# A two-layer graph kernel: masks of three groups read twice instead of sharing bytes with others

**Profiler page.** One profiled execution on the slowest core, in us unless ns is written; L12 is line 12 of the kernel. 1 busy time (PEld: TensorE's weight loads), 2 busy tenths in 40 slices (PEclk: granted clock), 3 DMA queues, 4 the chain that ended last, 5 costly groups with the idle time before them and its releaser, 6 DMA issues.

```text
span 447.1 us, 10561 instructions
## 1 busy us (share of the span) xinstructions
PE 392.3 (88%) x3978; PEld 319.5 (71%) x3978; DVE 330.3 (74%) x770; ACT 233.4 (52%) x376; POOL 120.4 (27%) x124
## 2 busy tenths in 40 slices
PE   3876667379989999989789689799999999999997
PEld 3776557279979999988779679699954455545576
DVE  6999999998879999999999999999546631101111
ACT  4867465266778888877578568687402000000000
POOL 4868773942101001226325432401001000000000
PEclk9997999779999999999999999999999999999999
DMA  8545534358698686876677587576000010000000
GB/s 283 170 136 189 189 103 151 126 188 277 231 337 312 226 280 248 284 268 240 194 239 275 188 278 264 190 248 240 0 0 1 0 49 23 1 23 23 25 25 23
DMA packets 22039, 73.19 MB, mean 164 GB/s; under 512 B 2688, under 2 KB 3584, under 8 KB 21888
## 3 DMA queue, kind: packets, MB, share of 16 engines
q1 hardware_dynamic: 21456, 71.51, 47.2%
q0 software_dynamic: 272, 1.33, 0.8%
q10 hardware_dynamic: 288, 0.07, 0.1%
HBM read 70.78 MB, written 2.11 MB: 163 GB/s over the span
## 4 chain that ended last, share of the span: by engine, by line
PE 54%; DVE 30%; issue 6%; ACT 4%; DMA 4%; DVEq 1%; POOL 0%; ACTq 0%; SPq 0%
PE aux L1030 25%; DVE key L663 14%; PE acc L947 12%; PE acc L951 6%; PE acc L949 6%; DVE pos L684 5%; DMA raw<-adj_dram 3%; DVE neg L691 3%; ACT M L445 2%; PE acc L1015 2%; DVE M L616 2%; DVE u L717 1%; DVE XAB L672 1%; DMA x<-x_dram 1%; PE aux L984 1%
## 5 line engine op out<-in xcount | busy, mean ns | idle before, releaser
L947 PE MATMUL acc<-XAB,pos 128*128 128x258 f16 x1008 | 233.6, 275 | 40.7 <-DVE neg L691 29.0
L951 PE MATMUL acc<-XAB,neg 128*128 128x129 f16 x1008 | 226.4, 225 | 0.0
L949 PE MATMUL acc<-XAB,neg 128*128 128x129 f16 x1008 | 223.3, 222 | 0.0
L445 ACT ACTIVATE M<-raw 128x1024 uint8<-128x1024 int32 (+1 forms) x128 | 128.9, 1047 | 43.8 <-DVE neg L691 31.8
L947 PEld LDWEIGHTS acc<-XAB,pos 128*128 128x128 fp8e4 x1008 | 101.7, 101 | 44.0 <-issue 28.7
L663 DVE TENSOR_SCALAR key<-s_row,nsj 128x512 uint8 (+1 forms) x192 | 115.6, 659 | 0.0
L951 PEld LDWEIGHTS acc<-XAB,neg 128*128 128x128 fp8e4 x1008 | 99.4, 99 | 13.6
L949 PEld LDWEIGHTS acc<-XAB,neg 128*128 128x128 fp8e4 x1008 | 98.6, 98 | 0.1
L1030 PE MATMUL aux<-M,h 128*128 128x512 fp8e4 (+2 forms) x448 | 71.2, 318 | 0.0
L851 DVE TENSOR_TENSOR tt<-acc,b 128x128 f32<-128x128 f32 x32 | 7.3, 285 | 77.0 <-PE acc L1015 77.0
L1030 PEld LDWEIGHTS aux<-M,h 128*128 128x128 f16 x448 | 38.7, 98 | 30.0
(11 more groups left out here) (112 smaller groups left out, 353.5 us busy)
## 6 DMA issues: line engine op xcount, KB each, us to landing
raw<-adj_dram SPq DMA_DIRECT2D x128, 512.0 KB, 4.2
x<-x_dram SPq DMA_DIRECT2D x8, 256.0 KB, 4.6
out_dram<-x SPq DMA_DIRECT2D x7, 256.0 KB, 2.0
s_row<-s_dram POOLq DMA_DIRECT2D x1, 1280.0 KB, 8.6
out_dram<-x SPq DMA_DIRECT2D x1, 128.0 KB, 1.7
out_dram<-x SPq DMA_DIRECT2D x2, 64.0 KB, 1.6
w<-w_dram ACTq DMA_DIRECT2D x1, 64.0 KB, 4.2
w0t<-w0t_dram SPq DMA_DIRECT2D x1, 64.0 KB, 7.9
```

Of the source, the lines that this page charges most:

```text
L445: a(M[:, ds(slot(g, late) + h * HJ * IG, HJ * IG)], raw[:, b * HJ * IG:(b + 1) * HJ * IG], ACT.Copy, scale=float(TWO if late else ONE)).th ...
L947: mm(acc[b][:, 0:2 * W], dp, XA[:, j, :, :].rearrange("p k w -> p (k w)"), start=first, stop=end, skip_group_check=True)
L949: mm(acc[b][:, 2 * W:3 * W], dn, XB[:, j, 0, :], start=False, stop=False, skip_group_check=True)
L951: last = mm(acc[b][:, 2 * W:3 * W], dn, XB[:, j, 1, :], start=False, stop=end, skip_group_check=True)
```

**Timings so far.**

| | us |
|---|---|
| time, median of 3 runs | 450.24 (448.62 to 451.67) |
| span of the profiled execution | 447.1 |
| TensorE busy | 392.3 |
| VectorE busy | 330.3 |
| ScalarE busy | 233.4 |
| GpSimd busy | 120.4 |
| 128 conversions of masks (ScalarE, L445) | 128.9, 1.047 each |
| 24 adds of masks (GpSimd, L317) | 37.2, 1.559 each |

**Reference program.**

```python
h = maximum(layernorm(x), 0)
hw = h @ W0.T
e = leaky_relu((hw @ a1)[:, None] + (hw @ a2)[None, :], 0.2)
x = x + softmax(where(adj > 0, e, -9e15), axis=1) @ hw      # first layer
h = maximum(layernorm(x), 0)
x = x + relu((adj * adj) @ h @ W1 + b1)                      # adj is 0 or 1
```

**Modification.** Groups 4 to 6 use the fifth slot one after another in the first layer, and nothing is kept of them. In the second layer their 48 pieces are loaded and converted again: groups 4 and 5 into the space of the first layer's weighted features, group 6 into the slot of group 0 once round 0 is summed. ScalarE runs 24 of these conversions before it copies round 0's sum, and 8 each before those of rounds 1, 2 and 3. The order of the rounds goes from 3, 7, 4, 0, 5, 1, 6, 2 to 0, 1, 2, 3, 7, 4, 5, 6. GpSimd's adds, the separating passes and the scale by 2 are gone.

```diff
-MERGED = NG - 1 - KEEP
-TWO = 0x40
-ORDER = [KEEP - 1, NG - 1] + [g for m in range(MERGED) for g in (KEEP + m, m)]
+AGAIN = [g for g in range(KEEP, NG - 1)]
+ORDER = [g for g in range(NG) if g not in AGAIN] + AGAIN
 ROUNDS = [(g, 0, NB) for g in ORDER[:-1]] + [(ORDER[-1], 0, 2), (ORDER[-1], 2, 1), (ORDER[-1], 3, 1)]
+AGAIN_BEFORE = {0: range(0, 24), 1: range(24, 32), 2: range(32, 40), 3: range(40, 48)}
...
-        def apart_of(m):
+        def again_of(m):
             w = NJ * IG
-            return XAB[:, :].bitcast(U8)[:, m * w:(m + 1) * w] if m < 2 else s_row[:, :].bitcast(U8)
+            return XAB[:, :].bitcast(U8)[:, m * w:(m + 1) * w] if m < 2 else M[:, 0:w]
...
@@ SyncE @@
                     load(g, h)
+            for m, g in enumerate(AGAIN):
+                for h in range(2 * NCH):
+                    sp.wait_ge(mask_made, (NG + m) * 2 * NCH + (h - RAW + 1))
+                    load(g, h)
...
@@ GpSimd @@
-            def merge(g, c):
-                own = M[:, (g - KEEP) * NJ * IG + c * CH:(g - KEEP) * NJ * IG + (c + 1) * CH].bitcast(U32)
-                new = M[:, KEEP * NJ * IG + c * CH:KEEP * NJ * IG + (c + 1) * CH].bitcast(U32)
-                pool.wait_ge(mask_made, (g * NCH + c + 1) * 2)
-                p.tensor_tensor(own, own, new, ALU.add).then_inc(merged, 1)
...
-            for g in range(1, KEEP - 1):
+            for g in range(1, NG):
                 deviations(g)
-            pool.wait_ge(neg_made, KEEP * NCH)
-            for g in range(KEEP, KEEP + MERGED):
-                for c in range(NCH):
-                    merge(g, c)
-                    if c == NCH // 2 - 1:
-                        deviations(g - 1)
-            deviations(NG - 2)
-            deviations(NG - 1)
...
@@ ScalarE @@
-                  ACT.Copy, scale=float(TWO if late else ONE)).then_inc(mask_made, 1)
+                  ACT.Copy, scale=float(ONE)).then_inc(mask_made, 1)
+            def mask_again(m, h):
+                b = h % RAW
+                if m == 2 and h == 0:
+                    act.wait_ge(agg_summed, 1)
+                act.wait_ge(raw_here[b], 16 * ((NG + m) * (2 * NCH // RAW) + h // RAW + 1))
+                a(again_of(m)[:, h * HJ * IG:(h + 1) * HJ * IG], raw[:, b * HJ * IG:(b + 1) * HJ * IG],
+                  ACT.Copy, scale=float(ONE)).then_inc(mask_made, 1)
...
             def slot_free(g, c):
-                act.wait_ge(merged, (g - KEEP - 1) * NCH + (c + 1))
+                act.wait_ge(neg_made, (g - 1) * NCH + (c + 1))
...
+            act.wait_ge(block_summed, NG * NCH * NB)
             for r, (g, _, nb) in enumerate(ROUNDS):
+                for k in AGAIN_BEFORE.get(r, ()):
+                    mask_again(*divmod(k, 2 * NCH))
                 act.wait_ge(agg_summed, r + 1)
                 if r >= 1:
                     act.wait_ge(y_made, r)
-                one = 2.0 if g >= KEEP else 1.0
-                a(uT[:, 0:nb * P], aux[r % 4][:, 0:nb * P], ACT.Copy, scale=1.0 / (one * SC)).then_inc(agg_here, 1)
+                a(uT[:, 0:nb * P], aux[r % 4][:, 0:nb * P], ACT.Copy, scale=1.0 / SC).then_inc(agg_here, 1)
...
@@ VectorE @@
-            dve.wait_ge(block_summed, NG * NCH * NB)
-            dve.wait_ge(merged, MERGED * NCH)
-            for m in range(MERGED):
-                own = M[:, m * NJ * IG:(m + 1) * NJ * IG].bitcast(U32)
-                v.tensor_scalar(apart_of(m).bitcast(U32), own, TWO * 0x01010101, None,
-                                ALU.bitwise_and).then_inc(apart, 1)
-                dve.wait_ge(apart, 2 * m + 1)
-                v.tensor_scalar(own, own, ONE * 0x01010101, None, ALU.bitwise_and).then_inc(apart, 1)
...
@@ TensorE, aggregate(r, j) @@
-                if KEEP <= g < NG - 1:
-                    src = apart_of(g - KEEP)
+                if g in AGAIN:
+                    src = again_of(g - KEEP)
+                    if j % HJ == 0:
+                        pe.wait_ge(mask_made, (NG + g - KEEP) * 2 * NCH + j // HJ + 1)
                 else:
                     src = M[:, slot(g, g >= KEEP):slot(g, g >= KEEP) + NJ * IG]
-                if j == 0 and r >= 2:
-                    pe.wait_ge(apart, min(r, NG - 1) - 1)
```

More of the change, by code:

```diff
@@ L208, in gat_sum_kernel @@
         e_steps, e_made = sems("e_steps e_made")
-        mask_made, merged, row_now, act_keys, keys_made, pos_made, neg_made = sems(
-            "mask_made merged row_now act_keys keys_made pos_made neg_made")
+        mask_made, row_now, act_keys, keys_made, pos_made, neg_made = sems(
+            "mask_made row_now act_keys keys_made pos_made neg_made")
         block_summed, u_high, u_low, u_made = sems("block_summed u_high u_low u_made")
@@ L218, in gat_sum_kernel @@
         act_scaled, act_high, h2_made = sems("act_scaled act_high h2_made")
-        apart, agg_summed, agg_here, y_made, y_used, o_made, stored = sems(
-            "apart agg_summed agg_here y_made y_used o_made stored")
+        agg_summed, agg_here, y_made, y_used, o_made, stored = sems(
+            "agg_summed agg_here y_made y_used o_made stored")
         EPI = 3
```

**After the run.** Run time went up by 2.3%.

The changed kernel takes 460.56 us (median of 4 runs, 459.87 to 461.06) against 449.43 us for the kernel before, measured beside it: a ratio of 1.023, 95% interval 1.0195 to 1.0265. It is slower, inside the forecast range and 3.4 us under the forecast 464. The profiled execution has a span of 458.3 us, against 447.1 before.

What follows compares the result with a forecast made beforehand. VectorE was taken to pace the first layer, and ScalarE's copies behind load-paced conversions to delay the second: 450.2 - 10 + 24.5 = 464.7. Predicted 464 us, range 455 to 471.

Steps and rivals of the forecast that it cites:

- The first layer's gain: First layer, 200 to 300 us: without GpSimd's adds TensorE waits less for VectorE's masks, about 10 us saved.
- the baseline: First layer: TensorE's idle 1.5 us from 150 to 200 us, assumed to remain in both later stretches, which idled 7.0 and 6.2.
- The separating passes: Already off the path, as TensorE is full all through the second layer: removing them brings nothing.
- The two waits: Second layer: TensorE waits some 14.5 us for round 0's copy behind 24 conversions, another 7.5 for the next behind eight.
- The third wait: Second layer: the third copy of a round's sum costs TensorE about 1.5 us, later copies nothing.
- the clock: Second layer: TensorE's clock may fall in the first pause, costing about 1 us more.

**Why the prediction was right, and which of its terms were off.**

**The main cause.** The kernel is slower since TensorE waits in the second layer for two copies of sums, which ScalarE makes only after 24 and then 8 more conversions of masks, and these go at the pace of their loads. TensorE idled 16.7 and 6.3 us there. From the first layer's end to the last copy it was 119.17 us before and 146.54 after, 27.4 more. With the same 48 loads and conversions spread so that fewer stand ahead of the early copies (8, 2 and 6 ahead of the first three, the rest later), it was 119.17 us again, and the kernel took 432.7 us instead of 460.56, 4% less than the kernel before; TensorE's whole wait for copies was 0.4 us. The forecast had direction and mechanism right: slower, 464 us, measured 460.56.

**The first layer's gain was mis-sized: forecast 10 us, measured 16.2.** That VectorE sets the pace beside GpSimd's adds was right. Three of its key operations take 1.25 us with only operations of 128x4 elements on GpSimd and 4.31 us beside three adds, and groups 4 to 6 took 107.45 us before and 91.24 after. With the adds cut from 512 words to 32 and all their waits kept, these groups took 91.24 us as well, and the kernel 435.03 us; with 24 adds put into the changed kernel that nobody waits for, it took 473.39 us, and these groups 102.97. So it is contention, and not the waits; the added ones were shorter than the old (1.34 us against 1.59), and whether that explains all of the 4.5 us by which they cost less wasn't separated. The failing step was the baseline. The forecast took TensorE's 1.5 idle microseconds from 150 to 200 us for the undisturbed state and subtracted them from both later stretches. But the first add started at 182.19 us, and all of that idle time lies behind 186.7 us, where group 4 begins; before, TensorE was busy 36.70 us of 36.70. The idle time of the three stretches, 1.5, 7.0 and 6.2 us, was therefore all to be gained: 14.75 us instead of 10. The remaining 1.5 us are time in which TensorE counts as busy, 92.70 us before and 91.24 after for the same groups; why is left open. The page "SBUF — State Buffer" of the Trainium skill, section "SBUF: two separate sides", says that VectorE and GpSimd share a port pair that one instruction locks for its whole length while the other engine is fully blocked; on VectorE's side the lock concerns operations in a two-port mode and, against a GpSimd operation that reads SBUF, those with two SBUF inputs. The split of two inputs, which grew from 0.69 to 1.60 us, agrees with it, and so do the keys at 4.31 us for three, about one add each, if they ran in a two-port mode, which no trace here shows.

**The separating passes were free, as forecast.** They are 13.8 us of VectorE; with them in place and the adds cut short, it was 119.17 us from the first layer's end to the last copy, the same as with them gone and the copies placed well.

**The two waits were sized nearly right.** The forecast had the first copy end 49 us after the first layer; it ended 50.7 after (359.04 - 308.31). It took a load to be slower than a conversion and 24 conversions to take 33 us; they took 35.3 (323.17 to 358.46), as the twenty that had to wait for a load came every 1.57 us and not every 1.5. With the loads left out, 24 took 22.8 us, and the kernel 442.49 us. So of the 27.4 us that the second layer lost, 19.3 came from the loads' pace and 8.1 from the conversions. The waits were 16.7 and 6.3 us, against 14.5 and 7.5 in the forecast; the second would have been 8.2 us, had TensorE not taken 1.9 us longer for its work between the two copies at the lower clock. The same page of the Trainium skill gives, as the share of one of two cores at a memory, about 358 GB/s between HBM and a core; the trace has 326 GB/s over the whole of the reloading, output stores among it, and 362 in its fastest stretch of 10 us.

**The third wait did not come, the clock cost more.** The forecast had 1.5 us for the third copy and 1 for the clock. TensorE was granted 0.50 to 0.84 of its clock from 340 to 380 us, with its work down to 0.9 us of ten in the pause. The projection and the 48 matmuls behind the second copy took 13.72 us (2.08 + 11.64), against 11.25 before (0.89 + 10.36): 2.5 us. That this is just the two forecast terms together is luck: with the second pause filled with matmuls that nobody uses and the clock at 1.00 behind it, TensorE waited 0.40 us for the third copy, not 1.5, and the second copy to the last took 82.29 us instead of 83.83. So 1.5 of the 2.5 us came back in that trace; its median time, 459.06 us, does not tell the two kernels apart. The 1.9 us behind the first pause did not reach the end, as far as the trace shows: ScalarE's conversions and their loads set the time of the second copy, and TensorE was waiting for it.

**The sum.** 16.2 us gained and 27.4 lost make 11.2, and the measured difference is 11.1. The forecast had 10 and 24.5. Its misses, 6.2 us too little gained and 2.9 too little lost, cancelled in part, so that the total came nearer than its terms.

**What to carry to other kernels.**

Work that is free by its sum can be dear by its place: with the conversions ScalarE is busy 57.3 of the 119.2 us that the second layer needs, but in a queue that runs in order, a copy of 0.6 us that TensorE waits for stood behind 35 us of conversions. Put the short operation that somebody waits for first, and give the filler no more pieces ahead of it than loads can have come by then. And before a stretch of the trace is taken for the undisturbed state, look whether the disturber has started in it; the mean time of whole groups (35.8 us beside the adds, 30.4 in their absence) is a safer measure than idle time in round windows.

**What the runs showed of the hardware.**

- Adds of 1.59 us on GpSimd cost VectorE some 0.9 us each (17.8 for 20, over four kinds of its operations), and adds of 128x32 words, 0.44 us by their records, cost nothing that shows: the key operations had a mean of 477 ns, against 478 without any. Nor did operations of 128x4 elements, though one is recorded at 1.13 us.
- TensorE's clock fell in short pauses too. With the loads left out TensorE idled 4.1 us, and the eight projection matmuls behind took 2.08 us, against 1.05 at the full clock (granted clock 0.76 from 340 to 350 us). With the pauses filled, 2.72 us of idle time were left, and they took 1.97. Behind waits of 1.03 and 0.40 us they took 1.16.
- Loads at 347 to 358 GB/s beside matmuls on all of TensorE's time did not slow it: 119.17 us for the second layer with and without them, at clock 1.00.
